# Token ranks, places and slot lists of a mixture-of-experts layer built unit by unit inside the front part

### What is the reference?

```python
B, T, D, E = 2-D tokens flattened: 2048 x 192, 8 experts, F = 768
logits = x_flat @ gate_w + gate_b
gates = jax.nn.softmax(logits / TEMP, axis=-1)
topk_gates, topk_idx = jax.lax.top_k(gates, TOP_K)                     # TOP_K = 2
topk_gates = topk_gates / (jnp.sum(topk_gates, axis=-1, keepdims=True) + 1e-09)
combine = jnp.sum(topk_gates[:, :, None] * jax.nn.one_hot(topk_idx, E, dtype=x.dtype), axis=1)
for e in range(E):
    h = jax.nn.gelu(x_flat @ w1[e] + b1[e], approximate=False)
    y = h @ w2[e] + b2[e]
    out = out + combine[:, e:e + 1] * y
```

### What does the change do?

VectorE and TensorE now rank and place each unit inside the front part. A step `pick` ranks the eight experts of a unit's tokens from the logits (a difference, compared with 0 or -1e-30 so that ties go to the lower expert). `count` and `place` give each choice its number within its own expert, each expert having a fixed stretch of 2,048 places, so nothing of the other units' totals is needed. `hot` makes three 128x128 bf16 one-hot operands for each of the 32 (column, choice) pairs in a ring of four, and `list` adds their products into one bank, which holds for each of 128 possible tiles the tokens in its rows. After the last unit, `total` and `table` count the tiles of each expert and pick the 40 used columns by one product. The gate weights are worked out after the first tiles' rows are in. Three late `warm` steps add 24 products that nobody reads. Rows of the token buffers are stored partition by partition (a partition's 16 tokens side by side), so a read-back of a unit takes one run of 3 KB per partition where it took two of 1.5 KB. The ring of `kv` goes from 8 to 6.

```diff
--- before.py
+++ after.py
...
+HOTS = 4
+KV_RING = 6
+LATE_WARM = {3: 5, 4: 7, 5: 12}
...
-Y_PAD = TOP * Z_ROWS
+Y_PAD = TOP * T + 1
...
-        if 0 <= s - 9 - 6 < BATCH:
-            got += [("gate", s - 9 - 6)]
+        u = s - 9 - 6
+        if 2 <= u < BATCH:
+            got += [("list", 2 * (u - 2)), ("list", 2 * (u - 2) + 1)]
+        if 1 <= u < BATCH:
+            got += [("count", u - 1), ("place", u - 1)]
+        if 1 <= u < BATCH - 1:
+            got += [("hot", 2 * u - 2), ("hot", 2 * u - 1)]
+        if 0 <= u < BATCH:
+            got += [("gate", u), ("pick", u)]
...
+    u = BATCH - 1
+    out += [("hot", 2 * u - 2), ("hot", 2 * u - 1), ("warm", 3), ("count", u), ("total", 0), ("list", 2 * u - 2),
+            ("list", 2 * u - 1), ("warm", 4), ("place", u), ("hot", 2 * u), ("hot", 2 * u + 1), ("list", 2 * u),
+            ("list", 2 * u + 1), ("table", 0), ("warm", 5)]
...
-                    rows = z_rows[1 + 2 * P * i:1 + 2 * P * (i + 1)].rearrange("(k p) c -> p k c", p=P)
+                    rows = z_rows[1:].rearrange("(p t) c -> p t c", p=P)[:, 2 * i:2 * i + 2]
...
-                rows = y_rows[TOP + TOP * 2 * P * u:TOP + TOP * 2 * P * (u + 1)]
-                sp.dma_start(y_back[:, u], rows.rearrange("(k p c) d -> p k (c d)", k=2, p=P)).then_inc(ld_y[u], 16)
+                rows = y_rows[1:Y_PAD].rearrange("(p t c) d -> p t (c d)", p=P, c=TOP)[:, 2 * u:2 * u + 2]
+                sp.dma_start(y_back[:, u], rows).then_inc(ld_y[u], 16)
...
-            act.wait_ge(top, 3)
+            act.wait_ge(shifted, BATCH)
             nc.scalar.activation(gates[:], logits[:], ACT.Exp).then_inc(gate_exp, 1)
+            nc.scalar.activation(h_f[:, 1, 0:1], logits[:, 0, 0:1], ACT.Gelu)
...
+            def pick(g):
+
+                ts, n = slice(2 * g, 2 * g + 2), 2
+                own, ranks = logits[:, ts], rank[:, 0:n]
+                dve.wait_ge(logits_done, g + 1)
+                link(nc.vector.tensor_tensor(own, own, gate_b_sb[:].unsqueeze(1).broadcast_to([P, n, E]), ALU.add))
+                link(nc.vector.tensor_tensor(diff[:, 0:n], own.unsqueeze(2).broadcast_to([P, n, E, E]),
+                                             own.unsqueeze(3).broadcast_to([P, n, E, E]), ALU.subtract))
+                link(nc.vector.tensor_tensor(beats[:, 0:n], diff[:, 0:n], lower_sb[:].unsqueeze(1).broadcast_to([P, n, E, E]),
+                                             ALU.is_gt))
+                link(nc.vector.tensor_reduce(ranks, beats[:, 0:n], AX.X, ALU.add))
+                nc.vector.tensor_scalar(chosen[:, ts], ranks, 1.5, None, ALU.is_lt).then_inc(chosen_done, 1)
+                dve.wait_ge(chosen_done, 2 * g + 1)
+                with nc.allow_low_precision(reason="whole numbers up to 16"):
+                    nc.vector.tensor_reduce(chosen_upto[:, g], chosen[:, 0:ts.stop].rearrange("p t e -> p e t"), AX.X,
+                                            ALU.add).then_inc(chosen_done, 1)
+                link(nc.vector.tensor_tensor(by_rank[:, ts], ranks.unsqueeze(2).broadcast_to([P, n, TOP, E]),
+                                             c_rank.unsqueeze(1).unsqueeze(3).broadcast_to([P, n, TOP, E]), ALU.is_equal))
+                link(nc.vector.tensor_reduce(gate_stat[:, 0, ts], own, AX.X, ALU.max))
+                nc.vector.tensor_tensor(own, own, gate_stat[:, 0, ts].unsqueeze(2).broadcast_to([P, n, E]),
+                                        ALU.subtract).then_inc(shifted, 1)
+
+            def place_unit(g):
+
+                ts, n = slice(2 * g, 2 * g + 2), 2
+                ps = filled_bank(dve, ("count", g, 0))[:, 0:n * E].rearrange("p (t e) -> p t e", t=n)
+                nc.vector.tensor_tensor(place_in[:, 0:n], ps, c_base.unsqueeze(1).broadcast_to([P, n, E]),
+                                        ALU.add).then_inc(place_done, 1)
+                dve.wait_ge(place_done, g + 1)
+                link(nc.vector.tensor_tensor(by_place[:, 0:n], by_rank[:, ts],
+                                             place_in[:, 0:n].unsqueeze(2).broadcast_to([P, n, TOP, E]), ALU.mult))
+                link(nc.vector.tensor_reduce(place_of[:, ts], by_place[:, 0:n], AX.X, ALU.add))
+                link(nc.vector.tensor_scalar(tile_of[:, ts], place_of[:, ts], 1.0 / P, ROUND, ALU.mult, ALU.add))
+                link(nc.vector.tensor_scalar(tile_of[:, ts], tile_of[:, ts], -ROUND, None, ALU.add))
+                link(nc.vector.scalar_tensor_tensor(out=row_of[:, ts], in0=tile_of[:, ts], scalar=-float(P), in1=place_of[:, ts],
+                                                    op0=ALU.mult, op1=ALU.add))
+
+            def hot(t):
+
+                for k in range(TOP):
+                    n = TOP * t + k
+                    if n >= HOTS:
+                        dve.wait_ge(listed, n - HOTS + 1)
+                    to = hots[:, n % HOTS]
+                    nc.vector.tensor_scalar(to[:, 0], iota[:], tile_of[:, t, k:k + 1], 0.5 - P / 2, ALU.subtract,
+                                            ALU.is_equal).then_inc(hot_done, 1)
+                    nc.vector.tensor_scalar(to[:, 1], iota[:], row_of[:, t, k:k + 1], c_own, ALU.is_equal,
+                                            ALU.mult).then_inc(hot_done, 1)
+                    nc.vector.tensor_scalar(to[:, 2], iota[:], row_of[:, t, k:k + 1], float(n + 1), ALU.is_equal,
+                                            ALU.mult).then_inc(hot_done, 1)
+
+            def table():
+
+                ps = filled_bank(dve, ("total", 0, 0))
+                nc.vector.tensor_scalar(n_tiles[:], ps[:, 0:E], 1.0 / P, 0.5 - 0.5 / P, ALU.mult, ALU.add).then_inc(tiles_done, 1)
+                dve.wait_ge(tiles_done, 1)
+                link(nc.vector.tensor_tensor(earlier[:], c_before, n_tiles[:], ALU.mult))
+                link(nc.vector.tensor_reduce(start[:], earlier[:], AX.X, ALU.add))
+                nc.vector.tensor_scalar(to_slot[:], c_seq, start[:], None, ALU.is_equal).then_inc(sel_done, 1)
+                nc.vector.tensor_scalar(begun[:], c_slot, start[:], None, ALU.is_ge).then_inc(sel_done, 1)
+                dve.wait_ge(listed, TT * TOP)
+                link(nc.vector.tensor_copy(slot_list[:], attn_bank[:, P:2 * P]))
+                nc.vector.scalar_tensor_tensor(out=slot_list[:], in0=attn_bank[:, 0:P], scalar=float(TT * TOP),
+                                               in1=slot_list[:].bitcast(F32), op0=ALU.mult, op1=ALU.add).then_inc(sel_done, 1)
+                ps = filled_bank(dve, ("table", 0, 0))
+                slots = ps[:, 0:SLOTS]
+                nc.vector.tensor_scalar(from_row[:], slots, 0.5, 0.25, ALU.mult, ALU.add).then_inc(from_done, 1)
+                link(nc.vector.tensor_scalar(slot_pad[:], slots, 0.5, c_pad, ALU.is_lt, ALU.mult))
+                link(nc.vector.tensor_tensor(to_row[:], slots, slot_pad[:], ALU.add))
+                nc.vector.tensor_scalar(expert_of[:], ps[:, SLOTS:2 * SLOTS], -1.0, None, ALU.add).then_inc(expert_done, 1)
+                nc.vector.tensor_scalar(expert_row[:], ps[:, SLOTS:2 * SLOTS], c_row, None, ALU.is_equal).then_inc(expert_done, 1)
+
...
+            def gate_weights():
+
+                g_sum, g_rec, top_sum = (gate_stat[:, k] for k in range(1, 4))
+                dve.wait_ge(gate_exp, 1)
...
-            g_max, g_sum, g_rec, top_sum = (gate_stat[:, k] for k in range(4))
-            dve.wait_ge(logits_done, BATCH)
...
-                                        row_of[:, t4].unsqueeze(3).broadcast_to([P, 4, TOP, P]),
-                                        ALU.is_equal).then_inc(hot_done, 1)
-
-
-            dve.wait_ge(listed, 1)
...
+                if j == -1:
+                    gate_weights()
...
+                    if i in LATE_WARM:
+                        pe.wait_ge(w_split, PIECES)
+                        for _ in range(LATE_WARM[i]):
+                            ins = mm(ps[:, 0:L], w_all[:, 0, 0:P], w_all[:, 0, 0:L], start=True, stop=True)
+                    else:
+                        for _ in range(WARM[1 + i]):
+                            ins = mm(ps[:, 0:L], blank[:, 0:P], blank[:], start=True, stop=True)
                     ins.then_inc(filled, 1)
+                elif step == "count":
+
+                    n, t0 = 2, 2 * i
+                    if i == 0:
+                        pe.wait_ge(mask_done, 4)
+                    pe.wait_ge(chosen_done, 2 * i + 1)
+                    ps = claim(pe, (step, i, 0))
+                    tiles = ps[:, 0:n * E].rearrange("p (t e) -> p t e", t=n)
+                    mm(tiles, before_me[:], chosen[:, t0:t0 + n], start=True, stop=False)
+                    if i:
+                        mm(tiles, all_ones[:], chosen_upto[:, i - 1].unsqueeze(1).broadcast_to([P, n, E]), start=False, stop=False)
+                    for t in range(n - 1):
+                        ins = mm(tiles[:, t + 1:], all_ones[:], chosen[:, t0 + t].unsqueeze(1).broadcast_to([P, n - 1 - t, E]),
```

(188 more changed lines are left out.)

22 lines of the change are left out of this document (4 added, 18 removed).

### What did one profiled run look like?

One profiled execution on the slowest core, in us unless ns is written; L12 is line 12 of the kernel. 1 busy time (PEld: TensorE's weight loads), 2 busy tenths in 40 slices (PEclk: granted clock), 3 DMA queues, 4 the chain that ended last, 5 costly groups with the idle time before them and its releaser, 6 DMA issues.

```text
span 447.9 us, 7017 instructions
## 1 busy us (share of the span) xinstructions
PE 389.8 (87%) x2255; PEld 328.1 (73%) x2255; DVE 232.2 (52%) x517; ACT 154.8 (35%) x361; POOL 183.9 (41%) x185
## 2 busy tenths in 40 slices
PE   8986999999999999730449999999999999999725
PEld 5754556587787667530449999999999999999613
DVE  0268556688651377969842434444344344344335
ACT  1025554534332222200014443444444444443213
POOL 1185001529850287989051443443443443422200
PEclk9568998999999999855558999999999999999955
DMA  6943000001330054661021111111111111110066
GB/s 158 242 132 123 1 0 1 0 1 43 98 109 0 1 160 129 182 159 52 0 60 35 42 51 55 41 52 55 42 51 53 46 54 48 49 33 19 29 211 219
DMA packets 26588, 31.80 MB, mean 71 GB/s; under 512 B 6161, under 2 KB 21594, under 8 KB 26554
## 3 DMA queue, kind: packets, MB, share of 16 engines
q1 hardware_dynamic: 22810, 22.40, 17.8%
q0 software_dynamic: 3744, 8.95, 6.6%
HBM read 23.83 MB, written 7.50 MB: 70 GB/s over the span
## 4 chain that ended last, share of the span: by engine, by line
PE 45%; DVE 8%; DMA 3%; issue 1%; POOL 0%; ACT 0%; SPq 0%; ACTq 0%; DVEq 0%; POOLq 0%
PE bank L1342 10%; PE bank L1330 6%; PE bank L1343 5%; PE bank L1314 3%; PE bank L1316 3%; PE bank L1318 3%; PE bank L1317 3%; PE bank L1319 3%; PE bank L1315 3%; PE bank L1295 2%; DVE t_tok L1064 2%; PE bank L1285 2%; DMA y_rows<-y_sb,to_row 1%; DMA y_back<-y_rows 1%; PE bank L1344 1%
## 5 line engine op out<-in xcount | busy, mean ns | idle before, releaser
L1038 DVE TENSOR_TENSOR h_lo<-bank,h_hi 128x384 fp32r<-128x384 f32 x78 | 39.9, 553 | 82.5 <-ACT h_hi L790 82.5
L678 POOL DMA_INDIRECT y_rows<-y_sb,to_row x39 | 38.5, 986 | 106.3 <-DVE y_sb L1046 102.9
L1342 PE MATMUL bank<-w_all,h_hi 128*128 x234 | 71.9, 369 | 0.8 <-DVE y_sb L1046 0.7
L1343 PE MATMUL bank<-w_all,h_lo 128*128 x234 | 58.6, 250 | 0.0
L781 ACT ACTIVATE h_f<-bank 128x384 f32<-128x384 f32 x78 | 38.4, 492 | 50.8 <-PE bank L1319 50.8
L669 POOL DMA_INDIRECT z_in<-z_rows,from_row x39 | 37.9, 972 | 30.9 <-DVE from_row L1006 14.2
L1342 PEld LDWEIGHTS bank<-w_all,h_hi 128*128 128x128 f32 x234 | 44.0, 188 | 1.2 <-issue 1.2
L1343 PEld LDWEIGHTS bank<-w_all,h_lo 128*128 128x128 f32 x234 | 44.7, 191 | 0.0
L773 ACT CAST zs_hi<-bank 128x256 fp32r<-128x256 f32 x39 | 14.6, 375 | 84.8 <-PE bank L1295 84.8
L652 POOL TENSOR_SCALAR var_eps<-mean_var 128x2 f32<-128x2 f32 x16 | 4.0, 248 | 76.7 <-DVE mean_var L864 76.7
L790 ACT CAST h_hi<-bank 128x384 fp32r<-128x384 f32 x78 | 33.4, 486 | 1.5 <-PE bank L1330 1.5
(11 more groups left out here) (202 smaller groups left out, 877.4 us busy)
## 6 DMA issues: line engine op xcount, KB each, us to landing
w_raw<-in_w_dram SPq DMA_DIRECT2D x8, 576.0 KB, 4.2
w_raw<-in_w_dram SPq DMA_DIRECT2D x8, 384.0 KB, 3.5
w_raw<-in_w_dram SPq DMA_DIRECT2D x16, 192.0 KB, 4.0
y_back<-y_rows SPq DMA_DIRECT2D x8, 384.0 KB, 6.5
t_tok<-in_x_tok_dram SPq DMA_DIRECT2D x1, 1536.0 KB, 8.7
z_rows<-z_tok SPq DMA_DIRECT2D x8, 192.0 KB, 2.7
xa<-in_x_rows_dram SPq DMA_DIRECT2D x4, 256.0 KB, 4.4
out_dram<-out_a SPq DMA_DIRECT2D x8, 128.0 KB, 2.1
```

Of the source, the lines that this page charges most:

```text
L678: nc.gpsimd.indirect_dma_start(out=y_rows, out_offset=bass.IndirectOffsetOnAxis(ap=to_row[:, j:j + 1], axis=0), in_=y_sb[:, j % Y_RING], i ...
L1038: nc.vector.tensor_tensor(h_lo[:, j % 2, three], bank[5 + half][:, 0:HALF].rearrange("p (k t) -> p k t", k=3), h_hi[:, j % 2, three].bitca ...
L1342: mm(dst, h_hi[:, j % 2, f], both, start=(f == 0), stop=False)
L1343: mm(dst[:, 0:C], h_lo[:, j % 2, f], both[:, 0:C], start=False, stop=False)
```

### How fast was the old version?

| what | before |
|---|---|
| time, median of 3 | 452.09 us (452.0 to 452.15) |
| profiled execution | 449.73 us, span 447.9 us |
| TensorE busy | 389.8 us, 87% |
| VectorE busy | 232.2 us, 52%, 517 instructions |
| ScalarE busy | 154.8 us, 35% |
| GpSimd busy | 183.9 us, 41% |
| mean granted TensorE clock | 0.889 |

### What happened to the run time?

Run time went up by 7.3%.

The changed kernel takes 485.23 us (median of 4, 480.83 to 488.15), the kernel before 452.12 us (median of 4, 452.0 to 453.15). The ratio is 1.0727, 95% interval 1.0666 to 1.0788: it is slower by 33 us. The ratio leaves out the longest of the four executions after, which ran at a lower clock. The profiled execution of the changed kernel took 483.37 us, with a span of 481.6 us; that of the kernel before took 449.73 us, 2.4 us less than its median.

What follows compares the result with a forecast made beforehand. The prediction took the serial chain between front part and tiles, mostly on VectorE, as the bound: list of rows 7 us later, 2.5 and 1 us given back, sum +3 to +4 us, so 455 us, range 445 to 465.

Steps and rivals of the forecast that it cites:

- the delay of the last logits: Between first and last logits: VectorE's added work makes the last logits come about 27 us later, near 223 us.
- 7 or 8 us of VectorE's idle time: Between first and last logits: only some 7 or 8 us of the 35 us added fit into VectorE's idle time.
- The bound: Serial chain from front part to tiles, nearly all on VectorE, sets the time; from_row comes 7 us later, near 234.
- The price of an undisturbed unit: VectorE's added work per unit, ahead of the next gate step: ranking 2.2 us, placing 1.3, 12 one-hots 1.8.
- 35 us of added operations: VectorE ahead of the last gate product: seven rankings 15.4 us, seven placings 9.1, six blocks of one-hots 10.8.
- The chain behind the last logits: From last logits to the list of rows: some 10.5 us in place of 30.4, removing about 20 us.
- second reason for the late list: GpSimd's last expert cuts wait for the last gate product, stand ahead of the gathers and end near 234 us.
- What was to be given back: Gains at the first tiles and in the read-back: about 2.5 us and 1 us.
- a warmer clock through the late products: At the first tiles: late products let them start at a warmer clock, saving about 2.5 us.
- the longer runs of the read-back: In the read-back: moving in longer runs saves 1 us.

### Why was the prediction wrong?

The prediction was 455 us, 445 to 465, with 0.60 on slower; the kernel took 485.23 us against 452.12 before, so the direction held and the size did not. The step that failed is the delay of the last logits, 27 us forecast and 48 measured: it had no term for the time in which GpSimd's weight cuts hold VectorE's operations, and it counted on 7 or 8 us of VectorE's idle time, of which 2.3 were taken up.

The main cause of the outcome is that VectorE, which became nearly full in this stretch (busy 72.6 of 77.3 us up to the last logits), got more work than left the path, and on top of it longer waits behind GpSimd's weight cuts. With the cuts of four of the eight experts made short in both kernels, the kernel before took 442.95 us and the changed one 461.11 us; VectorE then had 25 us more to do up to the list of rows, of which its gaps took up 6. So 18 of the 33 us come from the operations and 15 from being held (each to about 5 us), and the holding nearly vanishes when the cuts are short, 1.8 us of 26.5.

**The bound was named rightly.** The prediction said that VectorE's added work would delay the last logits by more than the chain behind them gets shorter. Leaving out 84 of the 96 one-hot operations, with TensorE's products kept in number and size, gave back 17 us (468.4 us), close to 84 times the 0.183 us that one takes undisturbed. Moving places and one-hots behind the last unit gave 490.29 us, no gain, as the same operations only stood elsewhere (VectorE busy 88.6 us up to the list, against 88.4).

**The price of an undisturbed unit was nearly right.** Forecast were 2.2 us for ranking, 1.3 for places and 1.8 for one-hots, 5.3 together; where GpSimd was idle they took 2.15, 1.27 and 2.19, 5.6 together. Of 35 us of added operations ahead of the last logits, 33.7 were measured.

**The term that was missing is the holding.** The prediction priced every operation as if alone and had the last logits 27 us late; they came 48 us late. Call excess what an operation takes over the shortest of its line and shape, nearly always beside a cut. VectorE's operations without excess grew from 19.1 to 52.8 us between 167 us and the last logits (+33.7), the excess from 3.1 to 19.8 us (+16.7), and its gaps shrank from 7.0 to 4.7 us (-2.3); together 48.0 us. The trace of the kernel before had shown this. A product of two tables of 256 elements took 2.28 us while a cut ran and 0.41 us outside any cut:

```profile
210.82 2.61 POOL L639 TENSOR_TENSOR w_all<-w_raw,w_all 128x1152 fp32r<-128x1152 f32 x1
...
211.43 2.28 DVE L981 TENSOR_TENSOR by_place<-by_rank,place_in 128x256 f32<-128x256 f32 x1
...
229.20 0.41 DVE L1020 TENSOR_TENSOR by_place<-by_rank,gates 128x256 f32<-128x256 f32 x1
```

The operations at 198.9 and 208.0 us took 1.64 and 1.75 us, also under cuts. The prediction read only undisturbed rows. Section "Who interferes with whom" of the page "SBUF — State Buffer" of the Trainium skill says that VectorE and GpSimd share one pair of SBUF ports, given as an exclusive lock for a whole instruction, and that a VectorE operation with two inputs in SBUF, or a tensor_scalar in a mode that takes both port pairs, can be shut out. The trace agrees for the cuts: a two-input operation at 245.93 us and a tensor_scalar at 178.07 us ended within 0.2 us of the cut (no run shows the mode it ran in), and the reductions that rank were never held (285 to 287 ns, all eight units). It does not for every operation of GpSimd: a two-input operation of 0.19 us ran at 177.62 us at its shortest beside one of GpSimd on two numbers per partition, which reads SBUF too (177.38 us, 0.73 us); as spans of GpSimd are rough in the profile, this is no proof.

**The idle time that was to take up 7 or 8 us took up 2.3.** Of the 7.0 us that VectorE was idle before, 6.3 were waits, nearly all for TensorE, and these did shrink to 0.6. But the gaps of some 0.03 us between one operation and the next grew from 0.7 to 4.1 us, as there are 242 operations up to the last logits where there were 66.

**The chain behind the last logits was 16.8 us, not 10.5.** The last expert's cuts start when the last gate product is done, just as the last unit is ranked, and 6.7 us of that ranking are holding. With short cuts it was 10.7 us. The prediction's second reason for the late list, that these cuts stand ahead of the gathers, did not bind: they ended at 253.4 us and GpSimd then waited 8.7 us for the list.

**What was to be given back, 3.5 us, was 0.8.** The prediction gave 2.5 us to a warmer clock through the late products and 1 us to the longer runs of the read-back. From the first tile product to the end the kernel takes 213.7 us instead of 214.5; how this divides between the two was not measured. The late products did not bring TensorE to the tiles at full clock: the steps between its first products are 0.32 us, as before, and the pace of full clock (0.17 us) is reached 4.5 us after the first of them where it took 5.6 us.

### What carries over to other kernels?

Before work is spread into a stretch to hide it, add up the busy time of the engine that will do it there: here it was 22 of 29 us busy, and cutting wide operations into eight sets of small ones, none shorter than 0.16 us, turned a 30 us chain into 45 us of operations (eight units of 5.6 us). Price them with what runs beside them: GpSimd's weight cuts cost 3.1 us up to the last logits while VectorE had waits there, and 19.8 us once it was filled with small operations. Moving the work or dropping single operations recovers little of that (23.5 and 25.9 us of 26.5 remained); shortening the operations that hold it does. To run them where VectorE has nothing to do would be the next thing to try; it was not run.

### What was not expected of the hardware?

A VectorE operation on 128x4 numbers took 2.64 us instead of 0.17 because a 2.62 us GpSimd operation had started 0.01 us earlier. When that operation was shortened to 0.39 us, it took 0.41. Of 32.7 us of cuts between 169.8 and 253.4 us VectorE lost 26.5 us, and with seven eighths of the one-hots gone it still lost 25.9 us. In a VectorE that always has a next operation the loss went by the length of GpSimd's operations, not by the number of its own; in the kernel before, with waits and reductions between, some 9 of 36 us were lost.
